# Attention over gathered edges: maximum bounded over t, bf16 one-pass products, and the gathered rows weighted on ScalarE

### Which function is being tuned?

```python
Wh = (x @ W_w + W_b).reshape(N, H, D)              # N=6250, H=2, D=128
s = jnp.einsum('nhd,d->nh', Wh, a_src)
t = jnp.einsum('nhd,d->nh', Wh, a_dst)
e = jax.nn.leaky_relu(s[src] + t[dst], negative_slope=0.2)
m = jax.ops.segment_max(e, src, num_segments=N)
ex = jnp.exp(e - m[src])
denom = jax.ops.segment_sum(ex, src, num_segments=N)
alpha = ex / denom[src]
agg = jax.ops.segment_sum(alpha[:, :, None] * Wh[dst], src, num_segments=N)
```

### Which lines change?

The maximum of a group is now taken over t of the member slots alone and put through s and the leaky relu once for each node. For that the table row carries three more f32 words, which hold t of both heads in three bf16 pieces each; they are written into `wh_table` by a DMA of their own in the stage ahead. The new step list has `pack_t`, `turn_t`, `spread_t` and `bound` in place of `mask` and the turned scores. s and the maximum are spread in one bf16 product a column, from pieces cut with bit masks. ScalarE multiplies the gathered rows by the weights, and TensorE sums them with the plain f32 membership matrix (`nodes`) in four products of 258 columns. Empty slots read an extra zero row. The stage is written out group by group, with no hardware loop, and the gathers read their indices from `slot_idx` itself. Lines that are taken out are mostly left out below; the functions before show them.

```diff
-PADLOC = 1000.0
+PADLOC = float(TILES * P)
...
-TW = 260
 HW = HD + 1
 TCOL = 2 * HW
+PW = TCOL + HEADS
+TW = PW + 3
+TPC = HEADS * PIECES
+TROWS = SUB * TPC
...
-        wh_table = nc.dram_tensor("wh_table", [TILES * P, TW], F32, kind="Internal").ap()
+        wh_table = nc.dram_tensor("wh_table", [TILES * P + 1, TW], F32, kind="Internal").ap()
...
+                    sp.wait_ge(parted, 1)
+                    with nc.allow_non_contiguous_dma(reason="the pieces of two numbers of a row"):
+                        sp.dma_start(wh_table[0:TILES * P, :].rearrange("(t p) c -> p t c", p=P)[:, :, PW:TW], t_part[:, :, :]).then_inc(t_out, 16)
+                    sp.wait_ge(t_out, 16)
...
+                    t_of = t_part[:, :, :].bitcast(BF16).rearrange("p t (h i) -> p t h i", i=PIECES)
+                    chain(v.tensor_copy(left[:, :, :], TS[:, :, 0:HEADS]))
+                    for i in range(PIECES):
+                        chain(v.tensor_copy(t_of[:, :, :, i], left[:, :, :]))
+                        if i + 1 < PIECES:
+                            chain(v.tensor_tensor(left[:, :, :], left[:, :, :], t_of[:, :, :, i], ALU.subtract))
+                    v.tensor_copy(SM[:, :, 0:HEADS], TS[:, :, HEADS:2 * HEADS])
+                    v.memset(SM[:, :, HEADS:2 * HEADS], -BIG)
+                    for i in range(PIECES):
+                        v.memset(bit_mask[:, i, :], -2 ** (8 * i))
+                    v.tensor_copy(iota4[:, :, :], iota[:, :, None].to_broadcast([P, P, SUB]))
+                    v.tensor_copy(eps[:, :], eps[:, :]).then_inc(parted, 1)
+                    v.tensor_scalar(lowered[:, :, :], ident[:, None, :].to_broadcast([P, HEADS, P]), -BIG, None, ALU.mult)
...
+                    v.tensor_copy(spread_to[:, :, :], of_col[:, :, None].to_broadcast([TROWS, SUB, P]))
...
+                        if s == 0:
+                            v.tensor_tensor(row, row, nul[:, 0:m], ALU.add)
...
         MRING = 4
+        LAST = 8
         carve = Carve(ACCW)
         G = [carve([SUB, TW]) for _ in range(RING)]
...
+        member = [carve([SUB, P], BF16) for _ in range(MRING)]
+        other = [carve([P, SUB], BF16) for _ in range(MRING)]
+        WG = [carve([SUB, TCOL]) for _ in range(2)]
+        own_node = [carve([P, SUB]) for _ in range(2)]
+        t_row = [carve([HEADS, P], BF16) for _ in range(2)]
+        t_flat = [carve([TROWS], BF16) for _ in range(2)]
+        assert carve.at <= ARENA - 1500
+        carve.at = keep.at
+        tile_max, top_z, top_e, above, drop = [[carve([HEADS]) for _ in range(2)] for _ in range(5)]
+        fade = [carve([HEADS]) for _ in range(4)]
+        cut = [carve([2 * PIECES - 1, 2 * HEADS]) for _ in range(4)]
+        at_slot = [carve([SUB, 2 * HEADS]) for _ in range(2)]
+        z, e_rec, expo, weight = [[carve([SUB, HEADS]) for _ in range(2)] for _ in range(4)]
         with ExitStack() as ps:
...
+            pX = [psum(ps, f"pX{i}", [P, SUB, HEADS, P]) for i in range(2)]
+            pE = psum(ps, "pE", [P, 512])
+            t_turn = pE[0:TROWS, 512 - P // 2:512].bitcast(BF16)
...
+            def steps_of(stages):
+                for j in range(GROUPS + LAST):
+                    for lag, fn in stages:
+                        if 0 <= j - lag < GROUPS:
+                            fn(j - lag)
...
                 def _(g):
...
+                    for k in range(GROUPS):
+                        if k >= RING:
+                            g.wait_ge(agg_ps, k - RING + 1)
                         for c in range(SUB):
...
+                            g.indirect_dma_start(G[k % RING][:, c, :], None, wh_table,
+                                                 bass.IndirectOffsetOnAxis(ap=slot_idx[0][:, k, c:c + 1], axis=0)).then_inc(got[k % RING], 16)
 
                 @block.scalar
                 def _(act):
...
+                    def members(k):
+                        act.wait_ge(otherT, k + 1)
+                        if k >= MRING:
+                            act.wait_ge(expanded, k - MRING + 1)
+                        act.activation(member[k % MRING], pM[:, :, :], ACT.Exp, scale=-BIG).then_inc(member_ready, 1)
+
+                    def falls(k):
+                        act.wait_ge(above_ready, k + 1)
+                        if k >= 2:
+                            act.wait_ge(fade_ready, k - 1)
+                        act.activation(drop[k % 2], above[k % 2], ACT.Relu, scale=-1.0).then_inc(drop_ready, 1)
+
+                    def fades(k):
+                        act.wait_ge(drop_ready, k + 1)
+                        if k >= 4:
+                            act.wait_ge(acc_done, k - 3)
+                        act.activation(fade[k % 4], drop[k % 2], ACT.Exp, scale=-1.0).then_inc(fade_ready, 1)
 
                     def weigh(k):
...
+                        act.wait_ge(expo_ready, k + 1)
+                        if k >= 2:
+                            act.wait_ge(scaled, k - 1)
+                        act.activation(weight[k % 2], expo[k % 2], ACT.Exp).then_inc(weight_ready, 1)
+
+                    def scale(k):
+                        act.wait_ge(weight_ready, k + 1)
+                        landed(act, k)
+                        if k >= 2:
+                            act.wait_ge(agg_ps, k - 1)
+                        for c in range(SUB):
+                            for h in range(HEADS):
+                                last = act.activation(WG[k % 2][:, c, h * HW:(h + 1) * HW], G[k % RING][:, c, h * HW:(h + 1) * HW], ACT.Copy,
+                                                      scale=weight[k % 2][:, c, h:h + 1])
+                        last.then_inc(scaled, 1)
+                    steps_of([(5, falls), (2, members), (5, fades), (6, weigh), (6, scale)])
 
                 @block.tensor
                 def _(pe):
...
+                    def turn_t(k):
+                        pe.wait_ge(t_packed, k + 1)
+                        if k >= 1:
+                            pe.wait_ge(t_spread, k)
+                        pe.transpose(t_turn, t_flat[k % 2], identb[:, :]).then_inc(t_turned, 1)
+
+                    def turn_other(k):
+                        pe.wait_ge(other_ready, k + 1)
+                        if k >= 1:
+                            pe.wait_ge(member_ready, k)
                         for c in range(SUB):
...
+                            last = pe.transpose(pM[:, c, :], other[k % MRING][:, :, c], identb[:, :])
                         last.then_inc(otherT, 1)
 
...
+                    def bound(k):
+                        pe.wait_ge(t_spread, k + 1)
+                        if k >= 2:
+                            pe.wait_ge(reduced, k - 1)
                         for c in range(SUB):
...
+                            pe.matmul(pX[k % 2][:, c, :, :], other[k % MRING][:, :, c], lowered[:, :, :], start=True, stop=False)
+                            last = pe.matmul(pX[k % 2][:, c, :, :], spread_to[:, c, :], t_row[k % 2][0:TROWS, :, :], start=False, stop=True)
+                        last.then_inc(bounded, 1)
+
+                    def expand(k):
+                        pe.wait_ge(member_ready, k + 1)
+                        pe.wait_ge(cut_ready, k + 1)
+                        pe.wait_ge(t_spread, min(k + 3, GROUPS))
+                        if k >= 1:
+                            pe.wait_ge(summed_at, k)
+                        for c in range(SUB):
+                            last = pe.matmul(pE[:, NARROW * c:NARROW * (c + 1)], member[k % MRING][:, c, :],
+                                             cut[k % 4][:, PIECES - 1:, :].rearrange("p i q -> p (i q)").bitcast(BF16).rearrange("p (x b) -> p x b", b=2)[:, :, 1],
+                                             start=True, stop=True)
+                        last.then_inc(expanded, 1)
 
                     def aggregate(k):
...
+                        pe.wait_ge(scaled, k + 1)
+                        pe.wait_ge(hot_ready, k + 1)
+                        if k >= 2:
+                            pe.wait_ge(acc_done, k - 1)
+                        for c in range(SUB):
+                            last = pe.matmul(pA[k % 2][:, 0:TCOL], own_node[k % 2][:, :, c], WG[k % 2][:, c, :], start=(c == 0), stop=(c == SUB - 1))
                         last.then_inc(agg_ps, 1)
...
+                    steps_of([(5, expand), (2, turn_t), (1, turn_other), (7, aggregate), (2, bound)])
 
                 @block.vector
                 def _(v):
                     v.memset(arena[:, 0:ACCW], 0.0).then_inc(acc_zero, 1)
                     v.wait_ge(acc_zero, 1)
...
+                    full = [P, P, SUB]
+                    max_tile, add_tile = [None] * SUB, [None] * SUB
 
                     def others(k):
...
+                        if k >= MRING:
+                            v.wait_ge(otherT, k - MRING + 1)
+                            v.wait_ge(bounded, k - MRING + 1)
```

(168 more changed lines are left out.)

119 lines of the change are left out of this document (23 added, 96 removed).

### What does the profiler show before the change?

The page is one execution under the profiler, slowest core; times in us unless marked ns, Lnnn a source line. Parts: engine busy times, 40 slices in busy tenths (PEclk is TensorE's granted clock), DMA queues, the critical chain, the costliest instruction groups (busy, mean ns, idle before and its releaser), DMA issues. The chain is left out here.

```text
span 4212.5 us, 83069 instructions
## 1 busy us (share of the span) xinstructions
PE 3372.6 (80%) x19886; PEld 2614.7 (62%) x19887; DVE 2763.4 (66%) x6925; ACT 1766.7 (42%) x5369; POOL 2498.7 (59%) x2953
## 2 busy tenths in 40 slices
PE   0199995799999999999928999999766666666664
PEld 0067774699999999999923444444355554544453
DVE  9989885878777877777775434343355555555553
ACT  0011110456555655555511222222166666666663
POOL 0057675677777777777702333333277777777774
PEclk9999999999998999989868999999977878888886
DMA  3112122344444444443642323232233333333336
GB/s 116 27 22 20 20 20 44 86 100 102 101 101 102 101 101 101 101 101 101 87 106 91 139 119 139 119 139 119 120 102 103 103 104 103 104 104 103 103 103 126
DMA packets 175653, 400.68 MB, mean 95 GB/s; under 512 B 76126, under 2 KB 106037, under 8 KB 169302
## 3 DMA queue, kind: packets, MB, share of 16 engines
q0 software_dynamic: 126336, 254.22, 25.7%
q1 hardware_dynamic: 49238, 145.51, 9.0%
HBM read 277.27 MB, written 122.20 MB: 95 GB/s over the span
## 5 line engine op out<-in xcount | busy, mean ns | idle before, releaser
L918 POOL DMA_INDIRECT arena<-wh_table,idx_ring x1024 | 1036.2, 1012 | 360.9 <-issue 295.5
L1348 POOL DMA_INDIRECT arena<-rel_table,slot_idx x880 | 847.8, 963 | 279.7 <-issue 173.9
L1404 PE MATMUL rA<-arena 128*128 128x256 f32 x1760 | 618.5, 513 | 337.4 <-DMA arena<-rel_table,slot_idx 182.2
L1404 PEld LDWEIGHTS rA<-arena 128*128 128x128 f32 x1760 | 431.9, 257 | 437.6 <-ACT arena L1371 178.1
L1452 DVE TENSOR_TENSOR X<-X,rA 128x256 f32 x880 | 369.3, 420 | 492.8 <-PE rA L1404 490.8
L1298 PE MATMUL qH<-arena,hT 128*128 128x512 f32 x1568 | 687.7, 596 | 0.0
L1156 POOL TENSOR_TENSOR inv_deg<-inv_deg,arena 128x16 f32 x880 | 260.3, 296 | 648.1 <-POOL inv_deg L1156 428.9
L936 ACT ACTIVATE arena<-arena,expo 128x128 f32<-128x128 bf16 x2048 | 623.1, 390 | 5.8 <-DVE expo L1063 5.8
L996 PE MATMUL pA<-arena 128*128 128x129 f32 x4096 | 576.8, 299 | 0.9 <-ACT arena L936 0.9
L366 POOL DMA_INDIRECT records<-arena x156 | 352.2, 2258 | 349.6 <-ACT arena L407 305.0
L996 PEld LDWEIGHTS pA<-arena 128*128 128x128 f32 x4096 | 532.6, 210 | 1.1 <-ACT arena L936 1.1
(11 more groups left out here) (231 smaller groups left out, 4926.4 us busy)
## 6 DMA issues: line engine op xcount, KB each, us to landing
rel_table<-arena SPq DMA_DIRECT2D x49, 2048.0 KB, 6.2
arena<-wh_table,idx_ring POOLq DMA_INDIRECT x1024
arena<-rel_table,slot_idx POOLq DMA_INDIRECT x880
wh_table<-proj SPq DMA_DIRECT2D x49, 130.0 KB, 2.3
arena<-wh_table SPq DMA_DIRECT2D x49, 130.0 KB, 2.1
X<-in_x SPq DMA_DIRECT2D x1, 6144.0 KB
out<-X SPq DMA_DIRECT2D x1, 6144.0 KB
arena<-in_L_gnn_W_r SPq DMA_DIRECT2D x2, 2048.0 KB
```

The costliest lines, as they stand in the source:

```text
L918: g.indirect_dma_start(G[sl][:, c, :], None, wh_table, bass.IndirectOffsetOnAxis(ap=idx_ring[sl][:, c:c + 1], axis=0)).then_inc(got[sl], 16)
L1348: g.indirect_dma_start(G1[k % RING][:, c, :], None, rel_table, bass.IndirectOffsetOnAxis(ap=slot_idx[1][:, k, c:c + 1], axis=0)).then_inc( ...
L1404: pe.matmul(qA[c][:, 0:DIM], W1[sl][:, c, :], G1[k.slot(RING)][:, c, :], start=True, stop=True).then_inc(agg1, 1)
```

### What were the times without the change?

| what | value |
|---|---|
| time, median of 3 runs | 4215.75 us (4212.16 to 4217.31) |
| time of the profiled execution | 4214.19 us |
| its span | 4212.5 us |
| mean granted TensorE clock | 0.903 of full speed |
| busy: PE, PEld, DVE, ACT, POOL | 80%, 62%, 66%, 42%, 59% |

### What happened to the run time?

The edit cost 14.1% of the run time.

| what | before | after |
|---|---|---|
| median time | 4216.53 us (4 runs) | 4811.26 us (4808.65 to 4812.04, 4 runs) |
| time after / before | | 1.1407, 95% interval 1.1388 to 1.1427 |
| profiled span, granted clock over it | 4212.5 us, 0.903 | 4809.3 us, 0.805 |
| first to last gather of the attention stage | 753.5 to 2100.4 us | 755.3 to 2697.4 us |

The kernel became 595 us slower. The stage from first to last gather grew from 1346.9 to 1942.1 us, by 595 us; before it 1.8 us were added, and behind it the two kernels need the same 2112 us. A group of 512 slots takes 7.59 us in place of 5.26.

A forecast was written before the change was run, and what follows sets the result against it. The prediction took a ring of waits between TensorE and VectorE to bound the attention stage: 3.7, 1.7 and 0.2 us, called 5.5 a group, times 256 = 1410, adjusted to about 1415 from 1350, giving 4280 us, range 4160 to 4400.

The forecast's parts named there:

- the ring: Attention stage: waits tying TensorE (3.7 us) and VectorE (1.7 us) were to set the pace, 5.5 us a group.
- 1.0 for eight bf16 products of 256 columns: TensorE's products in `bound`: counted at 1.0 us a group, within TensorE's 3.7 us of the round.
- slow stretches: Attention stage: unsized extra for TensorE's lower clock, added to 5.5 x 256 = 1410 us, less what overlaps.
- The full-clock length: One round of waits between TensorE and VectorE in the attention stage, forecast at 5.5 us at full clock.
- the aggregation: TensorE's four products in `aggregate`: about 1.8 us a group, with as many columns as the present 2.03 us.
- VectorE's part with the semaphores: VectorE's steps from `spread_t` to `others`, 1.7 us a round, plus 0.2 us for semaphores.
- the expected gain: Attention stage: at most some 70 us to win; the faster outcome, chance 0.33, had gathers pacing 1300 us, 4170 in all.
- The floor of 1280 us: Attention stage: all 1024 gathers stay, and at the usual pitch of 1.25 us they need at least 1280 us.
- The three-word DMA: Ahead of the attention stage: a few us more, mostly hidden under the record loads.

### Why was the prediction wrong in size, and which part of its mechanism held?

The forecast was 4280 us, in a range of 4160 to 4400; the kernel took 4811.

- **Main cause.** The four products a group with 24-row weights in `bound`. They stand in a ring of waits through TensorE and VectorE that sets the pace of the stage, take twice the time of wide ones (128-row weights) there, and together with TensorE's pause of 1.5 us in each round they pull its granted clock down to 0.67. With these four products replaced by four of 128 rows, the count and the waits kept and t left out, the kernel took 4199 instead of 4811 us.
- **What bounds it after (right).** I said the stage would end on the ring `others`, `turn_other`, `aggregate`, `bound`, `expand`, `turn_t`, `spread_t`, adds, and no longer on the gathers. With `others` written one group ahead, which opens the ring and changes nothing else, the time fell to 4247 us and the clock rose to 0.87, with the narrow products still in. With VectorE's maximum taken twice, outside the ring, it rose by only 6 us.
- **The term that was mis-sized: "1.0 for eight bf16 products of 256 columns".** They took 1.8 us at full clock. A price of 1.0 fits products of 128 rows, which start 0.11 us apart; but next to them a product with 24-row weights did not start for 0.21 to 0.24 us, and nor did the wide one behind it. Between wide products the weights of the next are loaded 0.11 us ahead of it, during the one before; at each change between 128 and 24 rows that lead is gone, and the load starts with its own product. "TensorEngine Tiling (Array Packing)" of the Trainium skill, section Key Properties, says that changing the tiling mode, and not just the tile, drains TensorE. The pitch of 0.22 against 0.11 us agrees, if the 24 rows stand as a tile of fewer rows, which the trace does not show.
- **The step that failed outright: the clock.** I counted the ring at 5.5 us at full clock and left half clock as "slow stretches", nearly cancelled by overlap. In fact every round had half clock in it, and 99% of the aggregations ran at least partly at it: the stage was granted 0.67, against 0.92 before, and a group took 7.59 us.
- **The full-clock length was near, in part by luck.** Sixteen wide products, which take TensorE as long, made a group of 5.96 us at clock 0.99, against 5.5 forecast. But `bound` took 1.75 us where 1.0 was counted and the aggregation 2.0 where 1.8 was, while VectorE's part with the semaphores took 1.4 where 1.9 was. The terms as they were written also add up to 5.6 and not 5.5 us, 26 us over the stage.
- **The sum.** 4811 less 4384 is 427 us for the clock: the same length of work without narrow products. 4384 less 4199 is 185 us for the products' own time in the ring. The rest, 4199 against 4217, is the gain that the change has without them, in a kernel that leaves t out: the stage takes 1331 instead of 1347 us.
- **Where the expected gain sits.** The floor of 1280 us from a pitch of 1.25 us was not reached in any run; 1331 us came nearest, and there GpSimd still waited 91 us for TensorE to release buffers, so the ring, 5.0 us a round at full clock, held the gathers back. With `others` ahead the gathers did set the pace, but took 1032 ns each instead of 1012, and the stage 1381 us, so that this way out of the ring still ends 0.7% slower than before.
- **The three-word DMA (right).** It was forecast to hide under the loads ahead of the stage; the first gather started 1.8 us later.
- **A rival theory of the clock.** Filling TensorE's wait of 1.4 us with idle products raised the clock to 0.85 and saved 243 us, as if the wait alone dropped it. But with only wide products, eight or sixteen a group, the clock stayed at 0.98 and 0.99 with a wait of 1.5 us in each group. The wait is one condition, the narrow products another; they are not the only ones, as with four wide products a group and nothing narrow, so less work and the same pause, the clock was 0.87. What of the narrow products the chip sees, their 24 rows, the gaps around them or the numbers that they stream, was not separated. "TensorE: Matmul & The Clock Gate" of the Trainium skill, Part 1, says that the clock is set by how busy the array has been recently. The run without the pause and the one with the pause filled agree with it (0.87 and 0.85); the busy share that the profile gives does not order the runs, with 81% at 0.67 and 71% at 0.98.

### What carries over to other kernels?

Look for a ring before counting engine loads: write down for each in-order list which step waits for which, and see whether a late step of one list feeds an early step of the other; here the time was in no engine's busy column, and moving one step by one lag gave back 564 us. A product with few contraction rows (few rows of weights) is not a small product: between wide ones it took twice their time, and in a ring with a pause the clock fell with it. So price it by a trace, and think of padding it to the full rows with zeros (that was not tried here, and no run here keeps t without narrow products). When TensorE's granted clock falls in a loop, test it by changing the kind of work at equal length, not only by filling the pause.

### What did the runs show of the hardware that was not expected?

- Products of 128x256 bf16 start 0.11 us apart when all load 128 rows, and 0.21 to 0.24 us apart when every second one loads 24 rows, at the same granted clock of 1.00.
- The reason is in the weight loads: with 128 rows throughout, a load starts 0.11 us ahead of its product, and at each of the 1792 changes between 128 and 24 rows it starts within 0.01 us of it. The one-row f32 weights in the second layer stop the loads for 0.33 us on either side in the same way.
- TensorE kept 0.98 to 0.99 of its clock with a pause of 1.5 us in each 5.2 or 6.0 us, with eight or sixteen wide products in `bound`; with four wide and four narrow ones in each round it fell to 0.67.
- Idle products can pay: six a group, read by nobody, made the kernel 243 us faster.
